# A graph attention layer on eight cores: a new opening, and the centring of later tiles moved to GpSimd

## The diff under test

- Opening: VectorE takes all statistics of the eight own tiles, pair by pair, and centres them. TensorE transposes the centred tiles and computes s1 and s2 of each as narrow products with two columns (`wa_col`), in two halves of four tiles. r is likewise made, cut and spread in two halves. The first four node tiles are weighed against the first 512 rows first, then against the second 512; TensorE follows that order, with the dots and the spread for the second half between its products.
- Loads: the score weights are asked for after two of the four pieces of x instead of after all four; the first pair of adjacency tiles comes as two transfers, ahead of x of group 1.
- Later groups: GpSimd centres all node tiles (ScalarE did); ScalarE takes the statistics of 6 of 8 tiles (4 before), 5 of group 1 as before; VectorE those of the rest.
- The matmuls on ones are 20, 4 and 5 instead of 12, 14 and 8; the marks of the branch hints stand in the middle of the main loop instead of near the end.

```diff
-BY_ACT = (2, 5) + (4,) * (GROUPS - 2)
+BY_ACT = (0, 5) + (6,) * (GROUPS - 2)
-WARM_FIRST, WARM_SECOND, WARM_THIRD = 12, 14, 8
+WARM_FIRST, WARM_SECOND, WARM_THIRD = 20, 4, 5
...
@@ sync
             for i in range(GROUP // 2):
                 sync.dma_start(x_own[:, 2 * i:2 * i + 2, :], x_dram[0][:, 2 * i:2 * i + 2, :]).then_inc(x_first[i], 16)
-            sync.dma_start(score_sb[:, :], score_dram).then_inc(attn_loaded, 16)
+                if i == 1:
+                    sync.dma_start(score_sb[:, :], score_dram).then_inc(attn_loaded, 16)
+            for k in range(PAIR):
+                sync.dma_start(adj_ring[:, 0, k, :], adj_dram[0][:, k, :]).then_inc(adj_first[k], 16)
             load_x(1)
-            load_adj(0)
+            load_adj(1)
...
@@ gpsimd
-            for n in range(GROUPS):
-                pool.wait_ge(chain_step, chain_before(n) + NORM_STEPS)
-                pool.tensor_tensor(rstd[:, group_of(n)], var_eps[:, group_of(n)], neg_half[:, :], ALU.pow) \
+            def centre(n, k):
+                if k < BY_ACT[n]:
+                    pool.wait_ge(act_mean_ready, act_measured(n) + k + 1)
+                elif k == BY_ACT[n]:
+                    pool.wait_ge(mean_ready, FIRST_STEPS + n)
+                j = n * GROUP + k
+                if n >= 2:
+                    pool.wait_ge(value_ready, j - 2 * GROUP + 1)
+                pool.tensor_scalar(centred[:, n % 2, k, :], x_tile(j), neg_mean[:, j:j + 1], 0.0, ALU.add, ALU.max) \
+                    .then_inc(centred_ready, 1)
+
+            for p, (first, end) in enumerate(PARTS):
+                if p >= 2:
+                    for k in range(GROUP):
+                        centre(p - 1, k)
+                pool.wait_ge(chain_step, chain_normed(p))
+                pool.tensor_tensor(rstd[:, first:end], var_eps[:, first:end], neg_half[:, 0:end - first], ALU.pow) \
                     .then_inc(rstd_ready, 1)
...
@@ scalar
+            keep_wa_col()
+            keep_centred_T(0)
+            keep_centred_T(1)
+            make_half_mask(0, 0)
             act.wait_ge(const_ready, 6)
+            exp_r(0)
             exps(0)
+            keep_wa()
+            value_high(0, 0)
             keep_r(0)
+            make_half_mask(1, 0)
+            value_high(0, 1)
+            keep_centred_T(2)
+            make_half_mask(2, 0)
+            value_high(0, 2)
+            keep_centred_T(3)
...
@@ vector
+            def centre(k):
+
+                if k % 2 == 0:
+                    dve.wait_ge(mean_ready, k // 2 + 1)
+                nc.vector.tensor_scalar(centred[:, 0, k, :], x_own[:, k, :], neg_mean[:, k:k + 1], 0.0, ALU.add,
+                                        ALU.max).then_inc(centred_ready, 1)
...
+            def finish_own(p):
+
+                dve.wait_ge(own_dotted, p + 1)
+                dve.wait_ge(rstd_ready, p + 1)
+                nc.vector.tensor_tensor(s1_own[:, tiles_of(p)], ps_own[p][:, :, 0], rstd[:, tiles_of(p)], ALU.mult) \
+                    .then_inc(s1_ready, 1)
+                nc.vector.tensor_tensor(s2_all[:, tiles_of(p)], ps_own[p][:, :, 1], rstd[:, tiles_of(p)], ALU.mult) \
+                    .then_inc(s2_ready, 1)
...
+            own_means(0)
+            centre(0)
+            centre(1)
+            own_means(1)
+            norm_own(0)
+            centre(2)
+            centre(3)
+            own_means(2)
+            centre(4)
+            centre(5)
+            finish_own(0)
+            measure(0, 6)
+            cut_r(0)
+            measure(0, 7)
+            word_r(0)
             pack(0)
+            means(6, 8, 3)
+            centre(6)
+            centre(7)
+            norm_own(1)
+            dve.wait_ge(r_ready, 1)
+            weigh_half(0, 0)
+            value_rest(0, 0)
+            weigh_half(1, 0)
+            value_rest(0, 1)
+            weigh_half(2, 0)
+            value_rest(0, 2)
+            finish_own(1)
+            weigh_half(3, 0)
+            cut_r(1)
+            value_rest(0, 3)
+            word_r(1)
+            pack(1)
+            dve.wait_ge(r_ready, 2)
+            for k in range(HALF):
+                weigh_half(k, 1)
...
@@ tensor
+            def transpose_centred(i):
+
+                if i == 0:
+                    pe.wait_ge(const_ready, 6)
+                for k in range(2 * i, 2 * i + 2):
+                    pe.wait_ge(centred_ready, k + 1)
+                    for c in range(KC):
+                        last = nc.tensor.transpose(ps_T[i][:, k % 2, c, :], centred[:, 0, k, c * PART:(c + 1) * PART],
+                                                   ident[:, :])
+                last.then_inc(centred_T_done, 1)
+
+            def dot_own(p):
+                pe.wait_ge(wa_col_ready, 1)
+                for k in range(HALF):
+                    if k % 2 == 0:
+                        pe.wait_ge(centred_T_ready, 2 * p + k // 2 + 1)
+                    for c in range(KC):
+                        last = nc.tensor.matmul(ps_own[p][:, k, :], centred_T[:, HALF * p + k, c, :], wa_col[:, c, :],
+                                                start=(c == 0), stop=(c == KC - 1))
+                last.then_inc(own_dotted, 1)
...
+            dot_wa_columns()
+            transpose_centred(0)
+            spread_wa()
+            transpose_centred(1)
+            dot_own(0)
+            transpose_centred(2)
             keep_clock_up(WARM_SECOND)
...
+            spread_r(0)
             keep_clock_up(WARM_THIRD)
...
+            for t in range(HALF):
+                add(0, t, ("high",))
+            pe.wait_ge(value_ready, 1)
+            for t in range(HALF):
+                add(0, t, ("rest",))
+            transpose_centred(3)
+            for j in range(1, HALF):
+                pe.wait_ge(first_half_ready, j + 1)
+                pe.wait_ge(value_ready, j + 1)
+                for t in range(HALF):
+                    add(j, t)
+                if j == 1:
+                    dot_own(1)
+                if j == 2:
+                    spread_r(1)
+            for j in range(HALF):
+                pe.wait_ge(word_ready, j + 1)
+                for t in range(HALF, OWN):
+                    last = add(j, t)
+                last.then_inc(word_used, 1)
+            for j in range(HALF, TILES - HELD):
+                if j == TILES // 2:
+                    hinted = pe.mark_branch_hint_location()
```

More of the change, by code:

```diff
@@ L189, in build_program @@
         acc = [ctx.enter_context(nc.psum_tensor(f"acc{t}", [PART, 512], FP32)) for t in range(OWN)]
-        ps_r = [acc[0], acc[OWN // 2]]
-        ps_wa = [acc[2][:, 0:F], acc[3][:, 0:F]]
+        ps_r = [acc[0], acc[HALF]]
+        ps_wa_col = acc[1][:, 0:2 * KC]
+        ps_wa = acc[3][:, 0:F]
+        ps_T = [acc[HALF + i].rearrange("p (k c n) -> p k c n", k=2, c=KC) for i in range(OWN // 2)]
+        ps_own = [acc[2 + 3 * p][:, 0:2 * HALF].rearrange("p (k a) -> p k a", a=2) for p in range(2)]
         ps_within = acc[0][:, F:F + 1]
@@ L199, in build_program @@
         x_loaded = [sem(f"x_loaded{i}") for i in range(X_RING)]
+        adj_first = [sem(f"adj_first{k}") for k in range(PAIR)]
         adj_loaded = [sem(f"adj_loaded{i}") for i in range(ADJ_RING)]
+        wa_col_done = sem("wa_col_done")
+        wa_col_ready = sem("wa_col_ready")
         wa_done = sem("wa_done")
         wa_ready = sem("wa_ready")
+        centred_T_done = sem("centred_T_done")
+        centred_T_ready = sem("centred_T_ready")
+        own_dotted = sem("own_dotted")
+        mask_half_ready = sem("mask_half_ready")
         act_mean_ready = sem("act_mean_ready")
@@ L321, in build_program @@
         HIGHS_IN = ((0, 1, 2), (3,), (4,), (5,), (6,), (7,), (), ())
[L322 to L328, removed]
+        ACT_MEASURED_IN = (((0, 1, 2), (3,), (4,), (), (), (), (), ()),) \
+            + (((0, 1), (2, 3), (4,), (5,), (), (), (), ()),) * (GROUPS - 1)
+        MEASURED_IN = (((), (5,), (6,), (7,), (), (), (), ()),) \
+            + (((6,), (7,), (), (), (), (), (), ()),) * (GROUPS - 1)
+        MEANS_AT = (4,) + (2,) * (GROUPS - 1)
         DOTTED_IN = ((), (), (), (), (0, 1), (2, 3), (4, 5), (6, 7))
@@ L412, in make_mask, with make_half_mask @@
                                      scale=EDGE).then_inc(mask_ready, 1)
+            def make_half_mask(j, half):
+                rows = slice(half * HALF_ROWS, (half + 1) * HALF_ROWS)
+                if half == 0 and j < PAIR:
+                    act.wait_ge(adj_first[j], 16)
+                elif half == 0 and j == PAIR:
+                    act.wait_ge(adj_loaded[1], 16)
+                nc.scalar.activation(mask[:, j, rows], adj_ring[:, j // PAIR, j % PAIR, rows], ACT.Relu,
+                                     scale=EDGE).then_inc(mask_ready if half else mask_half_ready, 1)
             def mean_by_act(n, k):
-                if n == 0:
-                    act.wait_ge(x_first[k // 2], 16)
-                elif k == 0:
+                if k == 0:
```

(151 more changed lines are left out.)

113 lines of the change are left out of this document (29 added, 84 removed).

## What the kernel has to compute

```python
h = maximum(layernorm(x), 0)              # x: 8192 x 256, no gain or bias
hw = h @ W                                # W: 256 x 256
s1, s2 = hw @ attn[:256, 0], hw @ attn[256:, 0]
e = leaky_relu(s1[:, None] + s2[None, :], 0.2)
e = where(adj > 0, e, -9e15)              # adj: 8192 x 8192 int32, symmetric, diagonal set
x = x + elu(softmax(e, axis=1) @ hw)
```

## Baseline

| | before |
|---|---|
| median of 3 runs | 209.99 us (209.8 to 210.2) |
| profiled execution | 210.43 us, span 208.5 us on the slowest core |
| TensorE busy | 194.2 us (93%) |
| VectorE busy | 162.5 us (78%) |
| ScalarE busy | 157.4 us (75%) |
| GpSimd busy | 15.2 us (7%) |
| DMA | 43.86 MB, mean 210 GB/s |

### Profiler output for the unedited kernel

The page is one execution under the profiler, slowest core; times in us unless marked ns, Lnnn a source line. Parts: engine busy times, 40 slices in busy tenths (PEclk is TensorE's granted clock), DMA queues, the critical chain, the costliest instruction groups (busy, mean ns, idle before and its releaser), DMA issues.

```text
span 208.5 us, 4578 instructions; the slowest of 8 cores (206.5 to 208.5 us)
## 1 busy us (share of the span) xinstructions
PE 194.2 (93%) x1670; PEld 170.5 (82%) x1670; DVE 162.5 (78%) x474; ACT 157.4 (75%) x364; POOL 15.2 (7%) x18
## 2 busy tenths in 40 slices
PE   8198999999999999999999999999999999999940
PEld 8088888888888888888888888888888888888820
DVE  0658999999999999999999999879976660144450
ACT  2859999999999999999999999999592000144430
POOL 1020003003000300300030030003000000000000
PEclk9759999999999999999999999999999999999995
DMA  5999999999999899989998999976000000001110
GB/s 141 306 333 347 305 313 341 321 319 335 346 308 292 300 255 294 299 283 322 313 289 240 314 291 292 251 236 204 0 0 3 2 0 3 0 32 47 53 62 22
DMA packets 7658, 43.86 MB, mean 210 GB/s; under 512 B 848, under 2 KB 1872, under 8 KB 2640
## 3 DMA queue, kind: packets, MB, share of 16 engines
q1 hardware_dynamic: 7632, 43.52, 66.9%
HBM read 42.47 MB, written 1.05 MB: 209 GB/s over the span
## 4 chain that ended last, share of the span: by engine, by line
PE 89%; DMA 4%; ACT 2%; DVE 1%; SPq 1%; issue 0%; DVEq 0%
PE acc L933 27%; PE acc L930 27%; PE acc L931 27%; DMA score_sb<-w_columns_attn 4%; PE acc L965 4%; PE acc L902 2%; PE acc L956 1%; PE acc L894 1%; SPq L348 1%; ACT act_out L429 1%; ACT act_out L423 1%; PE acc L912 1%; DVE mean_T L774 0%; DVE out_rows_sb L784 0%; DVE x_plus L778 0%
## 5 line engine op out<-in xcount | busy, mean ns | idle before, releaser
L933 PE MATMUL acc<-arena 128*128 128x257 f16 x512 | 139.5, 275 | 0.0
L931 PE MATMUL acc<-arena 128*128 128x257 f16 x512 | 139.0, 272 | 0.0
L930 PE MATMUL acc<-arena 128*128 128x257 f16 x512 | 138.7, 272 | 0.0
L681 DVE SCALAR_TENSOR_TENSOR arena<-r_bc,u_word,arena 128x1024 f32<-128x1024 f32 (+1 forms) x65 | 82.1, 1263 | 8.8 <-PE acc L933 8.7
L411 ACT ACTIVATE arena<-arena 128x1024 bf16<-128x1024 int32 x64 | 66.5, 1042 | 0.0
L931 PEld LDWEIGHTS acc<-arena 128*128 128x128 f16 x512 | 49.6, 97 | 8.2
L930 PEld LDWEIGHTS acc<-arena 128*128 128x128 f16 x512 | 50.4, 99 | 6.4
L933 PEld LDWEIGHTS acc<-arena 128*128 128x128 f16 x512 | 49.7, 97 | 6.5
L460 ACT ACTIVATE arena<-arena,value_scale 128x256 f16<-128x256 f32 x64 | 30.2, 494 | 0.1
L669 DVE SCALAR_TENSOR_TENSOR arena<-arena,value_scale 128x256 f16<-128x256 f32 x64 | 29.6, 473 | 0.0
L621 DVE SCALAR_TENSOR_TENSOR dot_out<-arena,wa_bc 128x256 bf16<-128x256 f32 x72 | 27.0, 417 | 3.2 <-ACT wa_bc L465 2.7
(11 more groups left out here) (61 smaller groups left out, 87.6 us busy)
## 6 DMA issues: line engine op xcount, KB each, us to landing
arena<-adj_columns SPq DMA_DIRECT2D x32, 1024.0 KB, 7.8
arena<-x_nodes SPq DMA_DIRECT2D x7, 1024.0 KB, 10.3
x_own<-x_nodes SPq DMA_DIRECT2D x4, 256.0 KB, 5.2
out_rows<-out_rows_sb SPq DMA_DIRECT2D x8, 128.0 KB, 2.0
score_sb<-w_columns_attn SPq DMA_DIRECT2D x1, 258.0 KB, 7.6
w_sb<-w_rows SPq DMA_DIRECT2D x1, 256.0 KB, 12.3
```

The source lines that it names most:

```text
L681: nc.vector.scalar_tensor_tensor(out=word[:, j % WORD_RING, rows], in0=r_bc[:, rows], scalar=u_word[:, j:j + 1], in1=mask[:, j % MASK_RING ...
L930: nc.tensor.matmul(sums, high, value_high, start=(j == 0), stop=False)
L931: last = nc.tensor.matmul(sums, rest, value_high, start=False, stop=False)
L933: last = nc.tensor.matmul(sums, high, value_rest, start=False, stop=(j == TILES - 1))
```

## Timing with the edit

Slower: a run takes 2.2% more time than it did.

The changed kernel takes 215.12 us in the median (212.79 to 215.35) against 210.0 us (209.8 to 210.2) before: ratio 1.0215, 95% interval 1.0146 to 1.0284. It is slower, since the whole interval lies above 1. (Two more executions took 213.13 and 215.61 us; the ratio counts all six.)

What follows compares the result with a forecast made beforehand. The prediction took TensorE to bound the kernel once its main loop runs. A start 3.6 us earlier, less some 2.1 us of new TensorE work, gave net 1.5 us: 208.5 us, between 206.2 and 210.8 us.

Steps and rivals of the forecast that it cites:

- No other engine has to give it more than it already gets: Main loop, read between 30 and 60 us: TensorE always busy at full clock, so relieving ScalarE and VectorE is worth little.
- The start: Start of the main loop: near 17.4 us instead of 20.98, 3.6 us earlier, with score weights expected near 7.5.
- The new work in the loop: TensorE in the loop: four transposes and four spreads at about 0.13 us, plus eight fp32 dots, some 2.1 us together.
- The clock as the rival: Opening's short TensorE bursts: loop starts at half clock, first half tiles wait; about 211 us; chance of slower 0.22.
- GpSimd's centring is harmless: Later groups: GpSimd has a whole group of eight tiles, some 21 us, for its eight centrings.
- The tail I leave as it is, the moved hints at nothing.: End of the kernel: tail unchanged, and moving the marks of the branch hints worth nothing.

## Looking back

### Why the prediction was wrong

It said 208.5 us, faster, by a start of the main loop 3.6 us earlier less 2.1 us of new work on TensorE. The changed kernel took 215.12 us against 210.0. The main cause of the slower kernel is the new opening: alone, in front of the old later groups, it took 214.56 us. It brings TensorE to its products before the other engines have anything in stock, and ScalarE (in its order of instructions) has five statistics of the next group still ahead of or around the upper half of node tile 4's values, so that TensorE stands still for about 3 us behind the first four node tiles. With these statistics left out the changed kernel took 210.16 us instead of 215.12.

- **"No other engine has to give it more than it already gets" was read from 30 to 60 us of the old kernel, and carried over to the first tiles of the new one.** This is the step that failed: the sum has no term for a wait of TensorE once the loop runs. In steady state TensorE waited for nothing. But before, ScalarE took three of those five statistics between 14.33 and 17.10 us, while it had nothing else to do until r could be computed. In the new opening it has transposed tiles, half masks and both halves of r ahead of them, and waits for some of these (2.29 us for the second adjacency pair, 1.57 us for the spread of r). So all five run between 27.43 and 34.3 us, ahead of or around the upper half of node tile 4 (33.43), though their x had landed by 16.99. On the profiled core VectorE, in order, waits 3.78 us for that half; TensorE waits about 3 us for VectorE on every core.
- **The start.** Put at 17.4 us; 17.48 on the profiled core, 15.9 to 19.2 over the cores. That the number was met on the core that the page shows is luck in part: the score weights, counted on near 7.5 us, landed at 9.22 there, and on the four cores where they landed at 7.6 to 7.9 the first product came at 15.9 to 16.3. The single number also hid that the slowest core counts: on cores where TensorE waited 1.6 to 2.3 us for the score weights behind the first matmuls on ones, it ran part or all of the opening at half clock, and with the opening alone two cores began at 20.99 and 21.45 us, later than any core of the old kernel's profiled execution (20.82 at most).
- **The new work in the loop.** Estimated at 2.1 us, measured at 3.6 on the profiled core. The eight fp32 dots were priced at 0.13 us each, about 1 us; in the trace they are sixteen matmuls and took 1.9 us, and between their two batches TensorE waited 0.3 us more. The four spreads took 0.96 us instead of 0.5. So there would have been little to gain even without the wait: with the statistics left out, on four cores whose clock stayed full, the first 300 products took 36.9 to 37.7 us, against 33.1 in the old kernel, while the start came 3.3 us earlier on the profiled core.
- **The clock as the rival.** The prediction's way to a slower kernel was the opening's short bursts: a loop that starts at half clock and half tiles that wait, about 211 us. On the profiled core the loop started at full clock. The clock fell later, behind gaps: the one around the dots and the 3 us wait. Together the two falls cost 2.8 us there. Without the statistics no core fell to the half level between 30 and 43 us. On two cores the clock did fall in the opening, as the rival had it, but behind the wait for the score weights.
- **GpSimd's centring is harmless**, as predicted. At 1720 ns against 495 ns on ScalarE it is slow, but with the part on later groups alone the kernel took 207.32 us, no more than the old one with the marks moved (207.15), and TensorE had no gap over 0.34 us in the loop up to the tail. The Trainium skill, page "GPSIMD Engine Reference", section "Elementwise — side-by-side cycle accounting", measures an elementwise add of 2,048 fp32 elements on GpSimd at 1.96 times VectorE's time. The distance here, for another operation on 256 elements a partition, is larger: VectorE's centrings of the own tiles took 351 ns each in the mean, GpSimd's 1720 ns.
- **"The tail I leave as it is, the moved hints at nothing."** The end became 3.6 us shorter, so the body of the change costs more than the times say: against 207.15 us, the old kernel with only the branch hints' marks moved, it is some 8 us. The old kernel's VectorE came to its last instruction 3.5 us behind the other engines; that vanished with the marks moved, with the later groups alone and with the opening alone, in the last two with the marks where they had been. So the end doesn't hang on the marks alone; what is left is the stream of instructions itself, and which property of it matters was not tried.

The clock of the opening as a separate loss is shown, but not priced: with five more matmuls on ones at the start all cores kept the full clock in the opening and began by 17.9 us, and yet the kernel took 216.61 us, since the wait of 3 us stayed and TensorE came to the end 3.5 to 3.7 us late on three cores.

### What to carry to other kernels

An earlier start of the bounding engine is worth only what its feeders have ready: follow the first tiles of every engine in order, up to the point where a stock has built up, with all work that used to fill the old opening's idle time; the busy shares of the steady state don't show it. Count a wait together with the clock that TensorE may lose after it, and take the slowest core, not the profiled one, for an opening that hangs on a transfer. Price a new instruction from a row of its own kind: a dot here was two matmuls in the trace, not one. Compare the time behind the last output as well: here a shorter end, worth 3.2 us with the marks alone moved (207.15 against 210.36 us beside it), hid over a third of the roughly 8 us that the body lost.

### What the runs showed of the hardware

- An engine can reach the end 2.9 to 3.7 us behind the others after the same branch: VectorE on all cores of the old kernel (2.9 to 3.6), TensorE on three of eight cores with five more matmuls on ones (3.5 to 3.7). With the branch hint's mark near the end both were seen, late (old kernel) and on time (opening alone).
- The Trainium skill, page "Runtime: NRT & Kernel Launch", section "Instruction fetch mechanics", says that a taken branch to a page that isn't loaded waits for a transfer of that page. Instruction transfers do run on two queues after 204 us in the old kernel, but also in the kernel with the marks moved, which ends on time; no run here shows which engine they were for.
- The granted clock fell to the half level of 1.2 GHz behind TensorE's waits of about 3 us on four of eight cores of the changed kernel and on seven of eight with five more matmuls at the start, and behind waits of 1.6 to 2.3 us for the score weights. On the other cores the same wait of about 3 us was followed by no fall.
- Beside GpSimd's centrings (1720 ns each) VectorE's lower halves took 499 ns instead of 473, and its whole weighings 1295 ns instead of 1279; with the later groups alone it was 498 and 1293.
